# DLRM tower: the top layers of a batch spread over eight steps, with four accumulators in one PSUM bank

### What does this kernel compute?

```python
e = jnp.stack([tbl_0[ids[:, 0]], ..., tbl_31[ids[:, 31]]], axis=1)   # 512 x 32 x 256
dots = jnp.einsum('bnd,bmd->bnm', e, e)
z = dots[:, iu, ju]                                # iu, ju = triu_indices(32, k=1)
h = jnp.concatenate([z, dense_ctx], axis=1)        # 496 + 16
h = jnp.maximum(h @ W_top1 + b_top1, 0.0)          # 512
h = jnp.maximum(h @ W_top2 + b_top2, 0.0)          # 256
y = h @ W_top3                                     # 512 x 1
```

### What does the change do?

Layers over eight steps.

The first layer's four quarters get a quarter of the bank mlp_ps each, where they shared two, so that no quarter of layer 1 waits for an activation. ScalarE does the four activations together. From the step t of the first quarter on: layer 1 at t to t+3, activations at t+4, layer 2 at t+5, its activations at t+6, layer 3 at t+7, and the result is kept at t+8 (before: layer 2 at t+4, layer 3 at t+5). The step t is now always two behind the batch's last gram, and the list of grams yields to the layers: none in a step with layer 2, at most one beside layer 1, else up to two. The last two tiles' products move from mlp_ps to xt_ps[0].

By these lists the end of the kernel reads as follows; batch 2's layer 1 has steps 51 to 54 in both.

| TensorE, in step | grams before | layers before | grams after | layers after |
|---|---|---|---|---|
| 49 | 50, 51 | | 47, 48 | |
| 50 | 52, 53 | | 49, 50 | |
| 51 to 54 | 54 to 57 | layer 1 | 51 to 54 | layer 1 |
| 55 | 58 | layer 2 | 55, 56 | |
| 56 | 59 | layer 3 | none | layer 2 |
| 57 | 60 | | 57, 58 | |
| 58, behind the last transposes | 61 | | 59, 60 | layer 3 |
| behind the loop | 62, 63 | | 61, 62, 63 | |

```diff
@@ -81,23 +81,27 @@
 
 
 
-GRAMS = []
+
+
+
+
+APART = 2
+RELU1, LAYER2, RELU2, LAYER3, KEEP = 4, 5, 6, 7, 8
+GRAMS, TURN = [], []
+
+
+def layer_passes(step):
+    return sum({LAYER2: 16, LAYER3: 4}.get(step - t, 10 if 0 <= step - t < 4 else 0) for t in TURN)
+
+
 for step in range(PAIRS):
     at = sum(map(len, GRAMS))
     due = [q for q in range(at, GRAM_PAIRS) if pairs_before(q) <= step]
-    GRAMS.append(due[:2] if len(due) >= UNIT or (len(due) > 1 and PAIR[step][0] not in HOT) else due[:1])
-STEP = {q: step for step in range(PAIRS) for q in GRAMS[step]}
+    most = 2 if layer_passes(step) < 10 else 1 if layer_passes(step) < 16 else 0
+    GRAMS.append(due[:most if len(due) >= UNIT or PAIR[step][0] not in HOT else min(most, 1)])
+    TURN += [step + APART for q in GRAMS[step] if q % (BT // 2) == BT // 2 - 1]
 
 ENDED = [[q // 4 for q in GRAMS[step] if q % 4 == 3] for step in range(PAIRS)]
-
-
-TURN = []
-for b in range(LAST):
-    step = STEP[BT // 2 * b + BT // 2 - 1] + 2
-    while max(map(len, GRAMS[step:step + 4])) > 1:
-        step += 1
-    TURN.append(step)
-
 
 
 SHARE = 22
@@ -105,8 +109,7 @@
 
 
 def passes(step):
-    layers = [{4: 16, 5: 4}.get(step - t, 10 if 0 <= step - t < 4 else 0) for t in TURN]
-    return 4 + 8 * len(GRAMS[step]) + sum(layers)
+    return 4 + 8 * len(GRAMS[step]) + layer_passes(step)
 
 
 HOT_LIST = [(HF * h + f, k, c) for h in range(len(HOT)) for f in range(HF) for k in range(KD) for c in range(CHUNKS[f])]
@@ -224,11 +227,11 @@
 
 
         def h1_ps(batch, n):
-            if batch == LAST and n < 2:
-                return xt_ps[n][:, 0, 0, :]
-            if batch == LAST:
+            if batch == LAST and n == 1:
+                return xt_ps[1][:, 0, 0, :]
+            if batch == LAST and n > 1:
                 return gram_ps[0][:, UNIT // 2 * (n - 2)].rearrange("p j f -> p (j f)")
-            return mlp_ps[:, n % 2, :]
+            return mlp_ps[:, n, :]
 
 
 
@@ -241,7 +244,7 @@
 
         def product_ps(t):
             if t >= TILES - 2:
-                return mlp_ps[:, t % 2, :]
+                return xt_ps[0][:, 1, t % 2, :]
             return gram_ps[t // UNIT % 2][:, t % UNIT].rearrange("p j f -> p (j f)")
 
 
@@ -377,7 +380,7 @@
             for j in quadrants:
                 held = gram_ps[u % 2][F * j:F * j + F, tiles, j, :]
                 if pairs == GRAM_PAIRS:
-                    held = mlp_ps[F * j:F * j + F, 0:2, :].rearrange("p g (j f) -> p g j f", j=J)[:, :, j, :]
+                    held = xt_ps[0][F * j:F * j + F, 1].rearrange("p g (j f) -> p g j f", j=J)[:, :, j, :]
                 last = copy(slots[F * j:F * j + F, u % 2, tiles, :], held)
             last.then_inc(done, 1)
 
@@ -452,12 +455,15 @@
                     if p == (HOT_ENDS[field - 2] + 1 if field >= 2 else HOT_FROM - 2):
                         mark(field)
                 for batch in range(LAST):
-                    if p == TURN[batch] + KH1:
+                    if p == TURN[batch] + RELU2:
                         for n in range(KH2):
                             relu2(batch, n)
-                    if p == TURN[batch] + KH1 + 1:
+                    if p == TURN[batch] + KEEP:
                         keep_y(batch)
             copy_last(dve, nc.vector.tensor_copy, 1)
+            for batch in range(LAST):
+                if TURN[batch] + KEEP >= LAST_PAIR:
+                    keep_y(batch)
             take_blocks(dve, nc.vector.tensor_copy, (0, 1), LAST_UNIT, FIRST_SIX, GRAM_PAIRS - 1, blocks_ready)
             take_upper(LAST_UNIT, FIRST_SIX, blocks_ready, 2 * UNITS)
             take_blocks(dve, nc.vector.tensor_copy, (0, 1), LAST_UNIT, LAST_TWO, GRAM_PAIRS, last_blocks_ready)
@@ -471,7 +477,8 @@
         def _(act):
             def relu1(batch, n):
                 act.wait_ge(b1_loaded, 16)
-                act.wait_ge(h1_done, batch * KH1 + (n + 1))
+
+                act.wait_ge(h1_done, batch * KH1 + (n + 1 if batch == LAST else KH1))
                 nc.scalar.activation(h1_sb[:, n, 0:N], h1_ps(batch, n), ACT.Relu,
                                      bias=b1_sb[:, n:n + 1]).then_inc(h1_ready, 1)
 
@@ -493,9 +500,12 @@
                     if u < LAST_UNIT - 1:
                         spread(act, nc.scalar.copy, ACT_CELLS, z_act, u)
                 for batch in range(LAST):
-                    if TURN[batch] <= p < TURN[batch] + KH1:
-                        relu1(batch, p - TURN[batch])
+                    if p == TURN[batch] + RELU1:
+                        for n in range(KH1):
+                            relu1(batch, n)
             copy_last(act, nc.scalar.copy, 0)
+
+            act.wait_ge(slots_ready, LAST_UNIT)
             take_blocks(act, nc.scalar.copy, (2, 3), LAST_UNIT, FIRST_SIX, GRAM_PAIRS - 1, blocks_ready)
             take_blocks(act, nc.scalar.copy, (2, 3), LAST_UNIT, LAST_TWO, GRAM_PAIRS, last_blocks_ready)
             spread(act, nc.scalar.copy, LAST_CELLS[1], z_act, LAST_UNIT)
@@ -571,7 +581,6 @@
 
             def last_gram():
 
-                pe.wait_ge(y_ready, LAST)
                 pe.wait_ge(last_xt_ready[0], 1)
                 product(TILES - 2)
                 pe.wait_ge(last_xt_ready[1], 1)
@@ -630,21 +639,19 @@
                     if 0 <= n < KH1:
                         if n == 0:
                             z_complete(batch)
-                        if n:
-
-                            pe.wait_ge(h1_ready, batch * KH1 + n)
                         context(batch, n)
                         layer1(batch, n)
-                    if n == KH1:
+                    if n == LAYER2:
 
                         pe.wait_ge(h1_ready, batch * KH1 + KH1)
                         for i in range(KH2):
                             layer2(batch, i, range(KH1))
-                    if n == KH1 + 1:
+                    if n == LAYER3:
                         layer3(batch)
                 for field, k, c in HOTS[p]:
                     hot(field, k, c)
-            gram(GRAM_PAIRS - 2)
+            for q in range(sum(map(len, GRAMS[:LAST_PAIR])), GRAM_PAIRS - 1):
+                gram(q)
             last_gram()
 
 
```

### Where does the old version spend its time?

One profiled execution on the slowest core, in us unless ns is written; L12 is line 12 of the kernel. 1 busy time (PEld: TensorE's weight loads), 2 busy tenths in 40 slices (PEclk: granted clock), 3 DMA queues, 4 the chain that ended last, 5 costly groups with the idle time before them and its releaser, 6 DMA issues.

```text
span 178.2 us, 3436 instructions
## 1 busy us (share of the span) xinstructions
PE 151.7 (85%) x1278; PEld 145.0 (81%) x1278; DVE 92.0 (52%) x257; ACT 71.9 (40%) x189; POOL 122.3 (69%) x144
## 2 busy tenths in 40 slices
PE   0351396999699989999799999999899979999894
PEld 0140395899699989999698999999799969999892
DVE  3700129384671962326667563665559883616701
ACT  2010016153351753216617366674336682623520
POOL 3777177777787777777777777777777777772700
PEclk9999999999999999999999999999999999999999
DMA  1389999999423333333333333333333333330000
GB/s 30 102 168 163 335 315 294 368 319 329 151 73 108 107 105 90 101 109 110 96 100 109 101 108 109 97 114 96 120 95 115 103 103 109 103 116 31 4 0 0
DMA packets 12272, 23.19 MB, mean 130 GB/s; under 512 B 2598, under 2 KB 7744, under 8 KB 12129
## 3 DMA queue, kind: packets, MB, share of 16 engines
q0 software_dynamic: 5760, 15.74, 29.8%
q1 hardware_dynamic: 6497, 7.25, 14.4%
HBM read 22.98 MB, written 0.00 MB: 129 GB/s over the span
## 4 chain that ended last, share of the span: by engine, by line
PE 71%; DMA 12%; POOL 4%; DVE 4%; issue 4%; ACT 3%; DVEq 0%; ACTq 0%
PE gram_ps L536 29%; PE hot_ps L550 15%; PE xt_ps L510 13%; DMA rows<-in_table,row_number 11%; PE mlp_ps L599 6%; POOL rows L321 4%; PE mlp_ps L607 4%; DVE z L313 2%; PE mlp_ps L585 2%; PE mlp_ps L617 1%; ACT hot_xt L481 1%; PE xt_ps L599 1%; DVE slots L381 1%; PE gram_ps L599 1%; DMA ids_sb<-in_ids 1%
## 5 line engine op out<-in xcount | busy, mean ns | idle before, releaser
L321 POOL DMA_INDIRECT rows<-in_table,row_number x64 | 61.7, 965 | 24.9 <-issue 18.3
L321 POOL DMA_INDIRECT rows<-in_table,hot_number x56 | 55.8, 996 | 17.1 <-issue 16.8
L510 PE MATMUL xt_ps<-identity,rows 128*128 128x128 f32 x238 | 39.1, 285 | 17.3 <-DMA rows<-in_table,row_number 17.3
L510 PEld LDWEIGHTS xt_ps<-identity,rows 128*128 128x128 f32 x238 | 28.4, 146 | 20.7 <-issue 12.3
L550 PE MATMUL hot_ps<-one_hot,hot_table 128*128 128x128 f32 (+2 forms) x272 | 35.7, 276 | 2.8 <-ACT hot_xt L481 2.7
L550 PEld LDWEIGHTS hot_ps<-one_hot,hot_table 128*128 128x128 f32 (+2 forms) x272 | 32.8, 192 | 3.3 <-issue 3.3
L536 PE MATMUL gram_ps<-xt 128*128 128x128 f32 x248 | 34.5, 287 | 1.2 <-DVE xt L360 1.1
L536 PE MATMUL gram_ps<-hot_xt 128*128 128x128 f32 x256 | 32.9, 276 | 1.2 <-issue 1.2
L536 PEld LDWEIGHTS gram_ps<-xt 128*128 128x128 f32 x248 | 31.9, 202 | 1.8 <-DVE xt L360 1.5
L536 PEld LDWEIGHTS gram_ps<-hot_xt 128*128 128x128 f32 x256 | 30.5, 192 | 1.7 <-issue 1.6
L313 DVE COPY z<-slots 32x32 f32<-32x32 f32 x133 | 29.8, 224 | 2.1
(11 more groups left out here) (45 smaller groups left out, 74.0 us busy)
## 6 DMA issues: line engine op xcount, KB each, us to landing
hot_table<-in_table SPq DMA_DIRECT2D x3, 896.0 KB
hot_table<-in_table SPq DMA_DIRECT2D x1, 1152.0 KB
ids_bc<-in_ids SPq DMA_DIRECT2D x1, 1032.0 KB, 11.7
rows<-in_table,row_number POOLq DMA_INDIRECT x64, 2.8
w1z_sb<-in_w1z SPq DMA_DIRECT2D x1, 1024.0 KB, 10.5
rows<-in_table,hot_number POOLq DMA_INDIRECT x56, 2.8
w_sb<-in_w SPq DMA_DIRECT2D x1, 512.0 KB, 8.6
hot_table<-in_table SPq DMA_DIRECT2D x3, 104.0 KB
```

The costliest lines, as they stand in the source:

```text
L321: nc.gpsimd.indirect_dma_start(rows[:, n % RING, :], None, table, bass.IndirectOffsetOnAxis(ap=numbers, axis=0),).then_inc(rows_landed[n % ...
L510: done = nc.tensor.transpose(tile_ps(n)[:, k, :], rows[:, n % RING, k * P:(k + 1) * P], identity[:])
```

### What were the times without the change?

| | us |
|---|---|
| time, median of 3 runs (180.12 to 180.46) | 180.4 |
| the profiled execution's own time | 180.31 |
| its span in the profile | 178.2 |
| TensorE matmuls busy | 151.7 (85%) |
| GpSimd busy | 122.3 (69%) |
| VectorE busy | 92.0 (52%) |
| ScalarE busy | 71.9 (40%) |

### Did it help?

The edit cost 2.2% of the run time.

| | before | after |
|---|---|---|
| time, median of 8 runs, us | 180.19 (179.91 to 180.46) | 184.2 (183.7 to 184.87) |
| the profiled execution's own time, us | 180.31 | 183.81 |
| its span, us | 178.2 | 181.9 |
| last gather issued, us | 159.46 | 161.64 |
| last transposes start, us | 163.31 | 164.53 |

The ratio is 1.0225 (95% interval 1.0206 to 1.0243): slower by 4.0 us. All engines are as busy as before, to within 1.2 us.

A forecast was written before the change was run, and what follows sets the result against it. GpSimd's gathers were taken to set the pace over most of the span, unchanged. At the end, 2.4 us more work less 1.0 us usable gave +1.4 us: 180.4 + 1.4 = 181.8 us, range 180.2 to 182.9.

The forecast's parts named there:

- The end: Behind the last transposes, five grams and layer 3 replace three grams: 2.4 us more, 1.0 us given back, +1.4 us.
- GpSimd's later spreading: At the end, unit 14 ends later, so GpSimd's spreading starts about 1.4 us later, beside the path, adding nothing.
- the gathers stay where they are: Over most of the span gathers set the pace; the last is still issued at 159.46 us.
- The mechanism of the opposite outcome: Last rows land earlier or gathers gain 0.9 us of short waits; TensorE stays the limit, 179.4 us; faster 0.16.
- The removed waits: Waits between layer 1's quarters, hardly seen, and 1.1 us for a VectorE copy; removal shortens TensorE's lag, not the gathers.

### Why the direction was right and the size wrong

The main cause, first: the change made the kernel 4.0 us slower (184.2 against 180.19, ratio 1.0225), where 1.4 was forecast, mainly through two things that its list of grams moved. One is ScalarE's spreading of a unit, which fell just ahead of a copy for which TensorE waits in step 27; TensorE stood for 2.95 us, where it had stood for 1.19, and the gathers fell 1.8 us behind. The other is two grams and layer 3 that were left behind the last gathered rows, 1.6 us net of what an earlier arrival of TensorE gave back. Both are read from traces, whose span grew by 3.7 us; the remaining 0.4 us was there before the changed work began, and in that stretch TensorE's granted clock was 0.60 and 0.55 in the changed kernel and 1.00 before. Putting the copy ahead of the spreading alone gave a ratio to the kernel before of 1.0097, making the two grams earlier alone (in step 56) 1.0117, and both together 0.999 (0.9972 to 1.0007).

**The end was read rightly.** The prediction put five grams and layer 3 behind the last transposes in place of three grams, 2.4 us more, of which an earlier arrival of TensorE gives back 1.0; that is the whole of the forecast. Measured: 2.53 us more, 0.96 given back. TensorE waits 0.90 us for the last rows, so it was starved, as forecast. With the two grams made earlier, the stretch from the last transposes to the last gram fell from 5.60 to 3.82 us and the time by about 1.9 us.

**GpSimd's later spreading was read rightly.** GpSimd's copies of the unit before the last into z were forecast to start later, beside the path and not on it. They end at 172.48 us and layer 1 starts at 173.03, released by VectorE.

**The step that failed: the gathers stay where they are.** The prediction took GpSimd's sequence of gathers as fixed, because in the kernel before it waited for TensorE only 4.8 us and 3.9 of that in one wait. That reading is right. It does not say how far TensorE may fall behind before GpSimd, which runs at most four pairs ahead, has to wait. In the changed kernel the last gather is issued at 161.64 us and not at 159.46: 2.18 later. Of these, 1.31 are the wait for TensorE at 91.87 us, and 0.52 are the next gather, which takes 1.91 us where it took 1.39. The last 0.4 us or so were there before; their likely source is the stretch from 30 to 34 us with the lower clock, ahead of all changed work, and no run shows that the change causes them. With the copy put ahead of the spreading the wait of 1.61 us is gone, and the time fell by 2.3 us, of which the trace shows 1.76 at this place.

**Why it was missed.** The list of grams was read for the end alone. Its other effect is that no grams stand in step 23, so that the unit of grams 16 to 19 ends in step 26 and not 25. In ScalarE's program that puts 1.77 us of spreading directly ahead of the copy of the finished hot fields. The kernel before showed TensorE waiting for such copies already, 2.7 us in two waits, of which the one in step 27 was 1.19:

```profile
PE hot_ps L550 <- ACT hot_xt L481: 2.7, 2, 1.5
```

TensorE was already waiting there for ScalarE, and so the moved piece cost it its full length: 2.95 us in place of 1.19 are 1.76 more, for 1.77 us of spreading. The gathers lost 1.31 of that; what TensorE had in hand against them took up the rest.

**The mechanism of the opposite outcome did not appear.** It was that TensorE would stay the limit to the end, because the last rows land earlier or the gathers gain short waits, and that the kernel becomes about 1 us faster. The wait of 0.90 us for the last rows rules it out, as does the kernel with two grams more ahead of them, which still waits 0.30 us.

**The removed waits gave nothing.** The layers spread over eight steps, the four quarters of a bank and the four activations together are all in the kernel with both edits, which takes 0.999 of the time before (0.9972 to 1.0007). The prediction said that removed waits would shorten TensorE's lag and not the gathers; no run takes them alone, but in sum nothing was gained. With the old list of grams and these parts alone the kernel takes 1.0032 (1.0006 to 1.0058). There too ScalarE's spreading stands ahead of the copy, because the hot fields end a step sooner; TensorE waits 1.46 us and a gather 1.66.

### What carries over to other kernels?

Where one engine paces a kernel and another follows within a fixed number of buffers, ask of a change not only what it adds to the follower's work but where the follower will stand longest, and what stands ahead of its releaser in that engine's program. A list that decides when one engine's units end decides by that when the other engines do their follow-up work; look at each place where the follower already waits for one of them. Before a small difference is put down to a change, compare the granted clock in the same stretches: here it differed ahead of all changed work. And at the end, count what is left behind the last data to arrive: here two grams done in time that had been idle cost next to nothing, and behind the last rows nearly their full length.

### What did the runs show of the hardware?

A gather that starts while VectorE builds a one-hot matrix is not over before that instruction is, but ends 0.81 to 0.83 us after it (one that starts in its last 0.1 us takes the usual 0.95). Rows of the changed kernel, its timeline:

```profile
65.71 1.23 DVE L445 TENSOR_TENSOR one_hot<-ids_bc,table_row 128x1024 f32<-128x1024 int32 x1 [1.18 <-PE hot_ps L560]
...
65.80 1.95 POOL L324 DMA_INDIRECT rows<-in_table,hot_number  x1 [0.30 <-issue]
...
92.72 1.49 DVE L445 TENSOR_TENSOR one_hot<-ids_bc,table_row 128x1280 f32<-128x1280 int32 x1
```

The gather issued at 93.12 us takes 1.91, and ends at 95.03, which is 0.82 us after VectorE's instruction (94.21). The one that meets the earlier build starts at 65.80, takes 1.95 and ends at 67.75, 0.81 us after it (66.94). In the kernel before, the pair is 91.38 + 1.39 = 92.77 against 91.95, again 0.82, and with the copy ahead of the spreading 90.73 + 1.46 = 92.19 against 91.37, again 0.82. Nearly all gathers that start outside a build take 0.94 to 0.97 us, and one that starts 0.15 us ahead of a build is not held. Rows of the kernel before:

```profile
85.11 0.94 POOL L321 DMA_INDIRECT rows<-in_table,hot_number  x1 [0.30 <-issue]
85.26 1.22 DVE L442 TENSOR_TENSOR one_hot<-ids_bc,table_row 128x1024 f32<-128x1024 int32 x1
...
90.48 1.47 DVE L442 TENSOR_TENSOR one_hot<-ids_bc,table_row 128x1280 f32<-128x1280 int32 x1
```

So the 0.52 us that the gather after the wait lost are no cost of its own: it began when 1.09 us of the build were still to come, and before the change when 0.57 were. The Trainium skill, "SBUF — State Buffer", in its section on the two separate sides of SBUF, says that VectorE and GpSimd share a pair of ports under an exclusive lock held for the whole instruction, by a VectorE instruction with two SBUF inputs among others, there against a GpSimd instruction that reads SBUF. The constant 0.82 us after the end, whatever part of the build the gather meets, agrees with a lock and not with a shared bandwidth.
